# Start of a fused attention and mixture-of-experts kernel: clearing, key placement and load order rearranged

**Profile.** The page is one execution under the profiler, slowest core; times in us unless marked ns, Lnnn a source line. Parts: engine busy times, 40 slices in busy tenths (PEclk is TensorE's granted clock), DMA queues, the critical chain, the costliest instruction groups (busy, mean ns, idle before and its releaser), DMA issues.

```text
span 316.3 us, 8162 instructions; the slowest of 8 cores (308.4 to 316.3 us)
## 1 busy us (share of the span) xinstructions
PE 267.3 (84%) x3116; PEld 220.2 (70%) x3116; DVE 197.2 (62%) x612; ACT 162.6 (51%) x323; POOL 60.5 (19%) x140
## 2 busy tenths in 40 slices
PE   2464596999999999999999999999789994783994
PEld 1341264689999866899998667899657774562993
DVE  4853494848655889445699684577888623652123
ACT  1230064997666756843235757633347871552462
POOL 6910165012210101301301101414000001010200
PEclk9755597999999999999999999999969997877599
DMA  3138762649417720031036200000750000000000
GB/s 81 53 91 215 175 209 60 162 96 287 116 35 230 242 56 2 2 71 33 0 120 231 87 0 3 2 3 2 236 162 3 2 4 0 0 3 0 2 0 8
DMA packets 13127, 24.42 MB, mean 77 GB/s; under 512 B 2033, under 2 KB 8226, under 8 KB 13090
## 3 DMA queue, kind: packets, MB, share of 16 engines
q1 hardware_dynamic: 12802, 23.78, 26.7%
q10 hardware_dynamic: 288, 0.13, 0.2%
HBM read 22.10 MB, written 1.64 MB: 75 GB/s over the span
## 4 chain that ended last, share of the span: by engine, by line
PE 66%; issue 8%; DVE 8%; DMA 7%; ACT 4%; POOL 3%; SPq 3%; POOLq 0%; DVEq 0%; ACTq 0%
PE PS L1501 16%; PE PS L1512 10%; PE PS L1449 10%; PE PS L1429 9%; PE PS L1403 7%; DMA M2T<-in_mask2T 4%; PE PS L1376 3%; DVE NM L1117 2%; PE PS L1425 2%; ACT PT L943 2%; DVE XN L1084 2%; SPq L703 2%; DMA CTX<-in_ctxT 2%; DMA k_parts<-KPARTS 1%; PE PS L1458 1%
## 5 line engine op out<-in xcount | busy, mean ns | idle before, releaser
L943 ACT ACTIVATE PT<-PS 128x1024 f32<-128x1024 f32 (+2 forms) x72 | 65.5, 944 | 16.2 <-PE PS L1429 12.2
L1117 DVE TENSOR_REDUCE NM<-PS 128x1 f32<-128x512 f32 (+1 forms) x96 | 55.9, 637 | 17.5 <-PE PS L1403 17.1
L1403 PE MATMUL PS<-KOPS,QOP 113*128 113x512 bf16 (+1 forms) x144 | 47.9, 404 | 7.5 <-DMA KOPS<-k_parts 6.5
L1501 PE MATMUL PS<-XNT,W 128*128 128x128 f32 (+1 forms) x384 | 52.2, 285 | 0.5 <-ACT XNT L896 0.5
L1512 PE MATMUL PS<-W,H 128*128 128x128 f32 (+1 forms) x352 | 50.8, 280 | 0.2 <-DVE H L1221 0.2
L1501 PEld LDWEIGHTS PS<-XNT,W 128*128 128x128 f32 (+1 forms) x384 | 48.1, 195 | 1.2 <-issue 1.1
L1512 PEld LDWEIGHTS PS<-W,H 128*128 128x128 f32 (+1 forms) x352 | 45.7, 193 | 1.5 <-DVE H L1221 0.4
L1429 PEld LDWEIGHTS PS<-QOP,KOPS 117*128 117x128 bf16 x544 | 36.0, 103 | 13.5 <-issue 2.7
L1429 PE MATMUL PS<-QOP,KOPS 117*128 117x128 bf16 (+3 forms) x544 | 42.8, 226 | 1.0 <-ACT PT L943 0.9
L1449 PE MATMUL PS<-PT,V 128*32 128x128 f32 (+3 forms) x1088 | 35.5, 271 | 1.2 <-ACT PT L943 1.2
L967 ACT ACTIVATE H<-PS,C 128x128 f32<-128x128 f32 x96 | 28.6, 370 | 15.2 <-PE PS L1501 8.0
(11 more groups left out here) (185 smaller groups left out, 337.1 us busy)
## 6 DMA issues: line engine op xcount, KB each, us to landing
W<-in_we SPq DMA_DIRECT2D x16, 512.0 KB, 5.3
W<-in_we SPq DMA_DIRECT2D x8, 544.0 KB, 4.4
W<-in_we SPq DMA_DIRECT2D x8, 384.0 KB, 3.6
k_parts<-KPARTS SPq DMA_DIRECT2D x12, 128.0 KB, 5.6
KOPS<-k_parts SPq DMA_DIRECT2D x8, 192.0 KB
KOPS<-k_parts SPq DMA_DIRECT2D x24, 64.0 KB
WA<-in_wattn SPq DMA_DIRECT2D x4, 256.0 KB, 10.9
R<-in_rows SPq DMA_DIRECT2D x1, 648.0 KB, 8.7
```

The lines of the kernel that those rows point to most:

```text
L943: act.activation(o, x, ACT.Exp, scale=SCALE).then_inc(*ends("exps"))
L1117: dve.tensor_reduce(m, x, AX.X, ALU.max).then_inc(*ends("maxima"))
L1403: pe.matmul(bank("scores", a, t, h)[:, 0:n], QOP[0:MASKED, h // 2, tile(t)], KOPS[0:MASKED, a % 2, h, 0:n], start=True, stop=True).then_in ...
L1501: ins = pe.matmul(o[0:z, tile(2 * i + j)], W[:, wslot(l, e), w:w + z], x, start=True, stop=True)
```

**Old kernel.**

| | us |
|---|---|
| median of 3 runs (lowest, highest) | 317.89 (315.33, 319.16) |
| profiled execution | 318.12 |
| its span, slowest core (all: 308.4 to 316.3) | 316.3 |
| TensorE busy | 267.3 (84%) |
| VectorE busy | 197.2 (62%) |
| ScalarE busy | 162.6 (51%) |
| GpSimd busy | 60.5 (19%) |

**Reference program.**

```python
# x: 4 x 256 x 128, context: 4 x 512 x 128, 16 heads of 8, 8 experts, four layers
x = x + L0_xattn(layernorm(x), ctx, mask_keys_of_layer_0)
x = x + L0_ffn(layernorm(x))      # top-2 of 8 experts, hidden 512
x = x + L1_xattn(ctx, layernorm(x))   # causal stairs for the first rows
x = x + L1_ffn(layernorm(x))      # gelu(x w1) * (x v1), hidden 352
x = x + L2_xattn(layernorm(x), ctx, mask_keys, mask_SxS2)
x = x + L2_ffn(layernorm(x))      # silu(gate) * up, hidden 256
x = x + L3_xattn(layernorm(x), ctx, ctx)
x = x + L3_ffn(layernorm(x))      # conv, self-attention, soft mixture of 8 experts, hidden 512
```

**Patch.** VectorE clears 12 of the 16 heads of the first key buffer where it cleared 8, GpSimd the other 4, and it clears the second buffer after the first maximum. The rows of the operand are rearranged so that each part of the keys is placed by two transfers where the mid part took four: 6 for an attention where there were 8. For the first attention three of the six are issued by ScalarE's queue. The context is loaded first; `wa1` and `wo0` are issued before the keys are placed, the masks and late weights after the first exponentials of (0, 1), and GpSimd's steps that read masks or late weights are listed behind later steps. The first 24 dummy products of 128 columns, behind the identity, become 8 of 512 columns on data that VectorE writes, ahead of the first keys; a facility for more of them (`fill`) has a threshold of 1000 us. The ones of the value operand are written by one step. Durations assumed by the scheduler and its priorities (`LEAD`) are new, so the fixed orders of all stages may differ.

```diff
-Q_MID, Q_LO, Q_HI = (0, 2), (2, 3), (3, 6)
-K_HI, K_MID, K_LO = (1, 4), (0, 4), (5, 6)
+Q_LO, Q_HI, Q_MID = (0,), (1, 3, 5), (2, 4)
+K_HI, K_MID, K_LO = (0, 3), (3, 5), (5, 6)
...
+DVE_WIDE = 12
+BEGIN = 0.75
+
+PAUSE, SPARE, FILL_US = 1000.0, 0.25, 0.216
...
-    for name, lag in (("ctx", 4.5), ("x", 5.0), ("wq0", 5.0), ("cols", 5.2), ("mask0", 5.0)):
-        add(("load", name), us=0.08, lag=lag, rank=50.0)
-    for name, lag in (("wk0", 4.2), ("wv0", 4.6)):
-        add(("act_load", name), us=0.05, lag=lag, rank=50.0)
-    for name in ("wo0", "wa1", "rows", "wrouter", "wa2", "mask2", "mask2T", "keep", "b2", "wa3", "wa4", "wconv"):
-        add(("load", name), ("k_place", 0, 2), us=0.08, lag=4.0)
+    last = None
+    for name, lag in (("ctx", 4.2), ("x", 3.3), ("wq0", 3.6), ("cols", 3.8), ("mask0", 3.0), ("wa1", 7.0), ("wo0", 6.0)):
+        add(("load", name), us=0.47, lag=lag, behind=[last], rank=50.0)
+        last = ("load", name)
+    last = None
+    for name, lag in (("wk0", 4.0), ("wv0", 4.2)):
+        add(("act_load", name), us=0.45, lag=lag, behind=[last], rank=50.0)
+        last = ("act_load", name)
+    for name in ("rows", "wrouter", "b2", "wa2", "mask2", "mask2T", "keep", "wa3", "wa4", "wconv"):
+        behind = [("k_place", 0, 2, 0)] if name in ("rows", "wrouter", "b2", "wa2") else [("exps", 0, 1, 0)]
+        add(("load", name), us=0.47, lag=8.0, behind=behind)
...
+    def cleared(b):
+        return [("wide_d" if i < DVE_WIDE else "wide", i) for i in range(16 * b, 16 * b + 16)]
+    add(("warm_data",), us=0.25, rank=90.0)
+    add(("warm",), ("warm_data",), us=3.4, takes=[("warm",)], empties=("warm",), rank=60.0)
...
+    for i in range(DVE_WIDE):
+        add(("wide_d", i), us=0.27, rank=20.0)
+    for i in range(DVE_WIDE, 32):
+        add(("wide", i), us=0.27, behind=[("maxima", 0, 0, 0)] if i >= 16 else (), rank=20.0 if i < 16 else 0.0)
+    add(("zeros", "queries"), us=0.95, rank=25.0)
+    add(("ones", "queries"), ("zeros", "queries"), us=0.15, rank=25.0)
+    add(("ones", "values"), us=0.85, rank=22.0)
...
+        add(("natural", "q", a), weights(a, "q"), us=0.42, behind=[("exps", 0, 1, 0)] if a > 1 else ())
+    add(("natural", "k", 4), weights(4, "k"), us=0.42, behind=[("exps", 0, 1, 0)])
...
+    add(("stairs",), us=1.6, behind=[("exps", 0, 0, 0)])
     for t in range(NT):
-        add(("unseen", t, 0), load("mask2"), us=0.75)
-        add(("unseen", t, 1), load("mask2T"), us=0.75)
+        add(("unseen", t, 0), load("mask2"), us=0.8, behind=[("exps", 1, 0, 0)])
+        add(("unseen", t, 1), load("mask2T"), us=0.8, behind=[("exps", 1, 0, 0)])
...
+            for m in range(2):
+                add((placing(a, m), a, part, m), ("k_store", a, part), *(cleared(a) if a < 2 else [("scores_t", a - 2, 1, NP - 1)]),
+                    us=0.85, lag=2.8)
...
+        CLEARED = [("wide", 15), ("wide", 31)]
+
+        def place_keys(eng, a, part, m):
+            eng.wait_ge(*signals.stored(a, part))
+            if a >= 2:
+                eng.wait_ge(*done("scores_t", a - 2, 1, NP - 1))
+            elif part == 0:
+                eng.wait_ge(*done(*CLEARED[a]))
+                if a == 0:
+                    eng.wait_ge(*done("wide_d", DVE_WIDE - 1))
+            x, y = (K_HI, K_MID, K_LO)[part]
+            src = k_parts[a, part, m * HALF:(m + 1) * HALF, :].rearrange("(d p) n -> d p n", p=NP)
+            o = KOPS[HALF * m + DH * x:HALF * m + DH * y, a % 2, m::2, :]
+            eng.dma_start(o, src.unsqueeze(0).to_broadcast([y - x, DH, NP, SK]) if y - x > 1 else src)\
+               .then_inc(signals.handle("k_place", a), 16)
...
-                first, end = (K_HI, K_MID, K_LO)[part]
-                blocks = [(first, end)] if part != 1 else [(0, 1), (4, 5)]
-                for m in range(2):
-                    src = k_parts[a, part, m * HALF:(m + 1) * HALF, :].rearrange("(d p) n -> d p n", p=NP)
-                    for x, y in blocks:
-                        r = HALF * m + DH * x
-                        o = KOPS[r:r + DH * (y - x), a % 2, m::2, :]
-                        sp.dma_start(o, src.unsqueeze(0).to_broadcast([y - x, DH, NP, SK]) if y - x > 1 else src)\
-                          .then_inc(signals.handle("k_place", a), 16)
...
+            def unread(n, *tenant):
+                for _ in range(n):
+                    pe.matmul(bank(*tenant), WARM[:, 0:P], WARM[:, :], start=True, stop=True)
+
             def warm():
-                pe.wait_ge(*done("identity_b"))
+                pe.wait_ge(*done("warm_data"))
                 room("warm")
-                for _ in range(24):
-                    pe.matmul(bank("warm")[:, 0:P], IDB[:, :], IDB[:, :], start=True, stop=True)
+                unread(8, "warm")
```

More of the change, by code:

```diff
@@ L136 @@
 ON = {
-    "pe": "warm keys values turn project query_rows scores shift_rows scores_t sums rows cols out forward_turn route up down "
+    "pe": "warm fill keys values turn project query_rows scores shift_rows scores_t sums rows cols out forward_turn route up down "
           "gates_turn gates_bias conv_turn conv own_keys own_key_rows own_values own_back",
-    "act": "act_load loaded kept high placed_a shifted exps summed c_kept forward_kept act gates_kept k_high k_mid v_kept table "
+    "act": "act_load k_place_act loaded kept high placed_a shifted exps summed c_kept forward_kept act gates_kept k_high k_mid v_kept table "
            "padded convolved own_k_high own_k_copied_a own_v_kept",
-    "dve": "wide_d root_scale stats scale rest mid low placed_v maxima recip divide added scaled inputs gates h weigh second k_rest k_masked "
+    "dve": "warm_data wide_d root_scale stats scale rest mid low placed_v maxima recip divide added scaled inputs gates h weigh second k_rest k_masked "
            "k_low mask_row specials spread own_part own own_k_rest own_k_mid own_k_low own_k_copied_v own_rows left left_own affine done",
@@ L151 @@
 LEAD = {
[L152 to L157, removed]
+        "c_kept": 9.4, "divide": 43.0, ("down", 0, 1): -1.6, ("down", 1, 0): -3.8, ("down", 1, 1): -35.0, ("down", 3, 0): -9.1,
+        "exps": -33.5, "forward_turn": 5.0, ("maxima", 2, 1): 8.0, "maxima": -24.9, "out": 12.8, ("project", 4, 0): -34.5,
+        "project": 12.1, ("query_rows", 1, 0): -1.8, "scale": -12.5, "scaled": 26.4, ("scores", 0, 0): 2.8,
+        ("scores", 2, 1): -1.7, ("scores", 3, 0): -5.2, ("scores_t", 0, 0): 3.6, ("scores_t", 1, 0): 6.4, "shift_rows": 12.3,
+        ("sums", 0, 0): 5.9, ("sums", 3, 1): -5.1, ("up", 0, 0): -13.2, ("up", 1, 0): -4.8, ("up", 2, 0): -10.9,
 }
@@ L165, in __init__ @@
     def __init__(self):
-        self.after, self.behind, self.us, self.lag, self.takes, self.empties, self.rank = {}, {}, {}, {}, {}, {}, {}
+        self.after, self.behind, self.us, self.lag, self.takes, self.empties, self.rank, self.many = {}, {}, {}, {}, {}, {}, {}, {}
     def add(self, step, *after, us, lag=None, takes=None, banks=1, empties=None, behind=(), rank=0.0):
@@ L217, in order @@
         bank_free = [0.0] * BANKS
-        emptied_by = [None] * BANKS
+        emptied_by, left_by = [[]] * BANKS, {}
+        emptiers = {}
+        for tenant in self.empties.values():
+            emptiers[tenant] = emptiers.get(tenant, 0) + 1
         held, places, emptied = {}, {}, {}
@@ L242, in order @@
                 places[tenant] = mine
-                emptied[tenant] = [x for x in dict.fromkeys(emptied_by[b] for b in mine) if x and ENGINE[x[0]] != "pe"]
+                emptied[tenant] = [x for x in dict.fromkeys(x for b in mine for x in emptied_by[b]) if ENGINE[x[0]] != "pe"]
             begun[step], ended[step] = begin, begin + self.us[step]
@@ L247, in order @@
             order[e].append(step)
[L248 to L251, removed]
+            tenant = self.empties[step]
+            if tenant:
+                left_by.setdefault(tenant, []).append(step)
+                if len(left_by[tenant]) == emptiers[tenant]:
+                    for b in places[tenant]:
+                        del held[b]
+                        bank_free[b], emptied_by[b] = max(known[x] for x in left_by[tenant]), left_by[tenant]
             for y in then[step]:
@@ L256, in order, with fill, placing @@
         assert sum(map(len, order.values())) == len(self.us), [x for x in self.us if x not in ended]
+        self.fill(order, places, emptied, begun, ended)
         return order, places, emptied, begun, ended
+    def fill(self, order, places, emptied, begun, ended):
+        stays = {b: [] for b in range(BANKS)}
+        left = {}
+        for step in self.us:
+            if self.empties[step]:
+                left.setdefault(self.empties[step], []).append(step)
+        for step in order["pe"]:
+            for tenant, _ in self.takes[step]:
+                for b in places[tenant]:
+                    stays[b].append((begun[step], max(ended[x] + self.lag[x] for x in left[tenant]), left[tenant]))
+        pe, last = [], None
+        for step in order["pe"]:
```

(94 more changed lines are left out.)

49 lines of the change are left out of this document (23 added, 26 removed).

**Effect.** The edit cost 2.4% of the run time.

The changed kernel took 324.98 us (median of 4 runs, 323.02 to 326.12) where the kernel before took 318.14 (4 runs, 315.33 to 319.16): a ratio of 1.0243, 95% interval 1.0188 to 1.0297. It is slower, by 6.8 us. The prediction was 303 us, faster by 15.

What follows compares the result with a forecast made beforehand. No engine was taken as full at the start, bound by chained transfers and steps held up in fixed lists. Earlier scores 9, plus earlier maxima 9, minus 3 of postponed TensorE work, gave 15 us: 303 us, range 296 to 309.

Steps and rivals of the forecast that it cites:

- The clearing mostly on VectorE, and the second buffer later: Start, splitting of the first keys: moving and delaying GpSimd's clearing of key buffers was to save 4 to 5 us.
- Warm keys products and the context first: Start, first key products: warming them and loading the context first was to save 1 to 2 us.
- The shorter store and fewer placements on two queues: Start, storing and placing the first keys: was to save 3 to 4 us before the first scores.
- GpSimd comes to the second half of the maxima 12 us after the scores begin: First maxima: early weights and masks listed later cut 21.3 us after the scores began to 12, 9 us more gain.
- the 3 us of keys, values and scores of the second tile: TensorE between first scores and maxima: second-tile work done there must be done later, some 3 us off the gain.
- Behind 56 us TensorE is nearly full and the gain should be kept: Stages behind 56 us: TensorE nearly full, so the summed 15 us should be kept.
- The way to the other side: Start: early weights and expert transfers crowd key stores, scores at 28 again, new orders cost some us: 320 us; slower 0.02.
- 18 to 20: Start: the time in us at which the first scores were to begin, 8 to 10 us earlier.

**Why the prediction was wrong.**

**The main cause.** The first attention's keys reach their operand 12.4 us later: first scores at 39.67 us on the mean of 8 cores, before at 27.26. TensorE has almost nothing to do in 24 to 40 us (0.17 us busy of 16), and behind 120 us the lag hardly changes: the VectorE step that stood at 126.6 us stands at 135.3, the one at 289.6 stands at 297.9.

What is shown to do this is the second queue. The keys are placed into the operand by six transfers, and ScalarE now issues three of them. Its queue shares the DMA engines with the expert weights and row constants that SyncE issues from 18.77 us, so that its 384 KB drain until 39.8. With those three placements put back on SyncE's queue alone the scores began at 32.87 us and the kernel took 320.66 us (changed: 324.98). With SyncE's weights held back until the keys were placed, and nothing else, they began at 30.87, but the late weights then held the time at 325.15 us. The Trainium skill, "DMA: Bandwidth & Descriptors", section "Queues, rings and completion order", has each DMA engine take turns between the queues that have work for it, packet by packet; the trace agrees in so far as ScalarE's queue moved 50 packets in 2 us beside 179 of SyncE's.

A placement of two or three repeated blocks in one transfer adds to it, since it runs on two or three DMA engines, where its small packets stand in line with the weights. With each placement cut into single blocks alone, queues as changed, the scores began at 32.57 us and the kernel took 320.17. How much of that is the change's own doing is open: it merged the mid part only, and the high part was a transfer of three blocks in the kernel before too.

A third difference was varied by no run. The kernel before issued the high part's placements, half of the bytes, at 10.84 us, while the low part was still being made; in the changed kernel all six are issued from 14.51 us on, behind the store of the low part. With the weights held back and single blocks the scores still began at 28.24 us, no earlier than before the change, though the low part was ready 2.8 us earlier on the slowest core.

**Step by step.**

- "The clearing mostly on VectorE, and the second buffer later, takes 4 to 5 us off the splitting of the keys." Wrong. The second buffer was listed later but with no wait, so GpSimd reached it at 8.95 us, and two small VectorE steps beside it still spanned 4.69 us (before: one of 4.38). The low part of the keys was ready at 14.05 us for 16.82, and most of these 2.8 us came from elsewhere: two VectorE steps of 2.12 us that stood ahead of it (at 14.11) now run before the stall. What I took from the diff was the scheduler's wish ("behind"), not a semaphore. With a real wait put there the steps took 0.82 us and the low part was ready at 10.3 us: the mechanism was right, and the change didn't make use of it. It is no cause of the slowdown, since the kernel before had the same stall; it is a part of the gain that failed to come (with that wait alone the scores began at 33.61 us and the kernel took 321.82). The Trainium skill, "GPSIMD Engine Reference", section "Specifications", has GpSimd's SBUF interfaces shared with VectorE, with contention when VectorE works in a 2-port mode or with two SBUF inputs; 4.69 against 0.82 us agrees with contention, and the trace does not tell the mode.
- "Warm keys products and the context first give 1 to 2 us." Right: the first pair of key products began at 4.83 us and took 1.28, where it began at 6.05 and took 2.07, so it ended 2.0 us earlier. Little of this was passed on, since the VectorE stall behind it ended only 0.8 us earlier (13.22 for 14.00).
- "The shorter store and fewer placements on two queues give 3 to 4 us." This is the step that decided it, and its sign was wrong. From the last issue of a placement to the first scores it was about 5 us (23.17 to 28.30), and became 22.2 (17.59 to 39.83). The second queue meant that the placements no longer stood ahead of the weights in one line; fewer transfers meant fewer engines for the mid part; and in the kernel before the high part had largely moved before the last six placements were issued at 18.24 us. I counted transfers and issue times, and never asked on how many engines each runs, though the page of the profile showed placements at 64 and 192 KB, and the trace had them at some 19 to 21% of the engines.
- "GpSimd comes to the second half of the maxima 12 us after the scores begin, where it took 21.3." Right: 11.8 us. With the scores where they then were, this is what kept the loss to 6.8 us: 12.4 later, less 9.5, plus the 3 us of keys, values and scores of the second tile that used to fill the gap, is 5.9; this is a sum, no run took it apart.
- "Behind 56 us TensorE is nearly full and the gain should be kept." Wrong too, and of little weight in the measured time, where the late start hid it (the move of the fourth attention's weights alone gave 323.32 us for 324.98). With SyncE's weights held back until the keys were placed, single blocks and a real wait ahead of the clearing, the scores began at 24.30 us, 15.4 earlier, and the kernel took 319.19 us: TensorE stood 5 to 7 us before the fourth keys, whose weights the new order of loads issues at 59.5 to 64 us. With these and the key mask moved forward as well, it took 312.17 us. What the early part gives has to be matched by each load behind it.
- The range stood on one sum. The way to the other side that I had named, crowded transfers and scores at 28 us again, at 320 us, was the right kind; it was priced by the longest wait then in the trace (13.57 us) and given 2% for over 2% slower. The transfers that were crowded were the placements, not the stores, and from the last issue to the scores they took 22.2 us.

That part of the forecast gain lay at the start and at the late weights is shown by the kernel with all four edits (SyncE's weights held back, single blocks, a real wait ahead of the clearing, the two late loads moved forward). At 312.17 us it is 1.6% below the kernel before, not the 5% forecast; its scores begin at 24.4 us, not 18 to 20, since the placements take about 12 us from their issue at 11.8 us even with nothing beside them. Why they do was not settled.

**What to carry to other kernels.**

A transfer that the next stage waits for belongs in the queue ahead of the bulk, or the bulk must wait for it: a second queue gives it no right of way, and takes away the one that the order of a single queue gave. Before transfers are merged, look in the trace at the share of the DMA engines that they keep busy; a transfer of three repeated blocks ran on 18.8% of the sixteen, three of them, and one of two blocks on 12.4%. A store that waits holds up every transfer listed behind it on its queue, even one whose data are ready. "Later in the list" delays a step only if something ahead of it waits, and a gain at the start is kept only if the loads behind it come earlier by as much.

**What the runs showed of the hardware that was not expected.**

- The issuing engine is held while its transfers drain slowly. ScalarE's three issues of placements took 8.72 us in all, the last one 6.6 us (up to 10.3 on another core), and ScalarE did nothing else: its next step stands at 24.34 behind 8.41 us of "issue". Six merged placements on SyncE alone took 9.50 us to issue. It is not the number of issues: six of single blocks took ScalarE 4.95 us.
- More DMA engines on the same small transfers gave little more bandwidth when they were alone: 18.8% of the engines moved 131 packets of about 1 KB in 2 us (67 GB/s), 42% moved 201 (95 GB/s). By these shares an engine spent, on average, 46 ns on a packet in the first case (0.188 x 16 x 2 us / 131) and 67 ns in the second; the share counts a packet's wait too.
- The granted clock reads 1.00 for the first 8 us of the kernel before, where TensorE had done nothing until 6.05 us, yet its first two key products took 2.07 us; at 41 us, also at 1.00, two such took 1.02 us, and at 36 us, in a stretch at 0.51, 2.05 us. Behind 3.6 us of dummy products they took 1.28 us. A granted clock of 1.00 in an idle stretch is no price for the first products in it.
